# A one-core decoder layer: query and key stacks of the first four batches moved in two pieces, FFN weight sums moved from ScalarE to VectorE

**Profiler page.** One profiled execution on the slowest core, in us unless ns is written; L12 is line 12 of the kernel. 1 busy time (PEld: TensorE's weight loads), 2 busy tenths in 40 slices (PEclk: granted clock), 3 DMA queues, 4 the chain that ended last, 5 costly groups with the idle time before them and its releaser, 6 DMA issues.

```text
span 171.6 us, 3864 instructions
## 1 busy us (share of the span) xinstructions
PE 156.7 (91%) x1457; PEld 129.8 (76%) x1457; DVE 107.6 (63%) x303; ACT 79.5 (46%) x175; POOL 66.0 (38%) x68
## 2 busy tenths in 40 slices
PE   7988989529999999999986999999999999899993
PEld 2446969429786878778865779888888997799993
DVE  0699973406656756757784437986688749946821
ACT  1215647691354443544444354444334988139400
POOL 3343599850009999999930000111111106000000
PEclk9999999975999999999999999999999999999999
DMA  5999579999939865333200000000000000010021
GB/s 139 312 370 372 212 177 219 225 216 221 223 74 301 204 207 152 130 133 133 125 9 0 4 0 0 0 6 0 0 0 2 4 0 0 4 37 26 17 83 54
DMA packets 9050, 18.82 MB, mean 110 GB/s; under 512 B 1572, under 2 KB 5988, under 8 KB 8776
## 3 DMA queue, kind: packets, MB, share of 16 engines
q1 hardware_dynamic: 8296, 17.61, 37.4%
q10 hardware_dynamic: 704, 0.90, 1.9%
q0 software_dynamic: 32, 0.07, 0.1%
HBM read 12.15 MB, written 0.92 MB: 76 GB/s over the span
## 4 chain that ended last, share of the span: by engine, by line
PE 68%; DVE 15%; DMA 8%; SPq 4%; ACT 2%; issue 2%; POOL 1%; DVEq 0%
PE bank L938 10%; PE bank L954 9%; PE bank L1024 9%; PE bank L1223 8%; PE bank L1165 6%; PE bank L1208 6%; DMA k_st<-part_s 5%; PE bank L1056 5%; SPq L273 4%; PE bank L1046 4%; PE bank L1035 3%; DMA x_s<-x 3%; PE bank L1064 2%; DVE stats L593 2%; PE bank L1071 2%
## 5 line engine op out<-in xcount | busy, mean ns | idle before, releaser
L454 ACT ACTIVATE pt_s<-bank 112x448 f32<-112x448 f32 x32 | 17.3, 545 | 23.3 <-PE bank L1046 23.2
L715 DVE TENSOR_REDUCE nmax<-bank 112x4 f32<-112x448 f32 x32 | 19.3, 620 | 9.2 <-PE bank L1035 8.8
L371 POOL TENSOR_TENSOR x_s<-x_s,b_s 112x256 f32<-112x256 f32 x8 | 5.8, 727 | 44.9 <-DVE x_s L794 44.9
L1024 PE MATMUL bank<-k_st,q_st 96*112 96x112 bf16 x128 | 13.3, 230 | 4.9 <-DMA k_st<-part_s 4.5
L1024 PEld LDWEIGHTS bank<-k_st,q_st 96*112 96x112 bf16 x128 | 10.6, 140 | 8.1 <-issue 5.9
L593 DVE BATCH_NORM_STATS2 stats<-x_s 112x6 f32<-112x256 f32 x24 | 9.6, 421 | 6.2 <-DMA x_s<-x 5.6
L1056 PE MATMUL bank<-pt_s,v_s 112*17 112x112 f32 x256 | 12.4, 265 | 0.7
L313 POOL TENSOR_SCALAR low_s<-w_s,thr 128x512 f32<-128x512 f32 x8 | 12.5, 1564 | 0.2 <-POOL thr L357 0.2
L314 POOL TENSOR_SCALAR w_s<-w_s,thr 128x512 f32<-128x512 f32 x8 | 12.5, 1565 | 0.0
L1165 PE MATMUL bank<-p2t_s,ctx_r 125*128 125x112 f32 x96 | 12.0, 275 | 0.0
L1024 PE MATMUL bank<-q_st,k_st 96*112 96x112 bf16 x128 | 11.8, 215 | 0.0
(11 more groups left out here) (120 smaller groups left out, 371.3 us busy)
## 6 DMA issues: line engine op xcount, KB each, us to landing
ctx_t<-ctx_cols SPq DMA_DIRECT2D x4, 750.0 KB, 18.7
ctx_r<-ctx_rows SPq DMA_DIRECT2D x4, 750.0 KB
q_st<-part_s SPq DMA_DIRECT2D x12, 224.0 KB, 5.8
k_st<-part_s SPq DMA_DIRECT2D x12, 224.0 KB, 8.6
w_s<-w_t SPq DMA_DIRECT2D x2, 1024.0 KB, 10.9
x_s<-x SPq DMA_DIRECT2D x2, 448.0 KB, 6.1
out<-x_s SPq DMA_DIRECT2D x8, 112.0 KB, 1.8
wqkv_s<-w_qkv ACTq DMA_DIRECT2D x3, 256.0 KB, 7.1
```

The source lines that it names most:

```text
L454: act.activation(pt_s[:, g % 2, :, :], banks[2 + g % 2][0:S, 0:GH * S].rearrange("p (h s) -> p h s", h=GH), ACT.Exp, scale=DH ** -0.5).the ...
L715: dve.tensor_reduce(nmax[:, b % 2, GH * g:GH * g + GH], banks[score_bank(b, g)][0:S, 0:GH * S].rearrange("p (h s) -> p h s", h=GH), AX.X, ...
L1024: pe.matmul(banks[bank][0:S, S * i:S * i + S], left[:, half, GH * g + i, toks], right[:, half, GH * g + i, toks], start=(i == 0), stop=False)
```

**Timings so far.**

| what | value |
|---|---|
| time, median of 3 | 173.26 us (173.09 to 173.75) |
| profiled execution, its own time | 173.35 us |
| its span in the profile | 171.6 us |
| TensorE busy | 156.7 us, 91% of the span |
| VectorE busy | 107.6 us, 63% |
| ScalarE busy | 79.5 us, 46% |
| GpSimd busy | 66.0 us, 38% |
| chain that ended last, TensorE's share | 68% |
| the same chain, DMA's share | 8% |
| DMA | 9,050 packets, 18.82 MB |

**Task.**

```python
# x (8,112,256), ctx (8,375,256), all float32
x = x + self_attention(layernorm(x))      # 16 heads of 16, w_qkv (256,768), w_out (256,256), banded mask
x = x + cross_attention(layernorm(x), ctx)  # one head of 256, Wq, Wk, Wv
x = x + ffn(layernorm(x))                 # 256 -> 1024 -> gelu -> 256, ternary weights

def _ternary(w):
    scale = jnp.maximum(jnp.mean(jnp.abs(w)), 1e-08)
    w_t = jnp.clip(jnp.round(w / scale), -1.0, 1.0)
    return w + jax.lax.stop_gradient(w_t - w)
```

**Modification.** The stacks of half 0 are laid out as two units of two batches, each copied by its own 12 DMAs (112 KB each) with its own semaphore; half 1 stays one unit of 12 DMAs (224 KB each). TensorE waits for unit 0 before batch 0, for unit 1 before batch 2 and for the last before batch 4. The sums of absolute FFN weights become four reductions on VectorE, one ahead of each remainder of half 1. GpSimd forms the third parts of half 1 ahead of its bias adds. The scores of batch 0 start in banks 2 and 3, and several waits of TensorE (the cross-attention weights, the clearing of the values' bank, the last remainder) move from before batch 0 to the place of first need. The inverse-root steps of the layer norms (`root_guess`, `newton_step`, `norm_rows(0)`) get other places in VectorE's order.

```diff
 HT = HB * S
+QT = HT // 2
 NG, GH = 4, 4
...
             wh_s = sb("wh_s", [P, 3, KD, D], F32R, first)
-            part0_s = sb("part0_s", [P, 2, PARTS, KD, HT], BF16, first)
+            part0_s = sb("part0_s", [P, 2, PARTS, 2, KD, QT], BF16, first)
             rest_s = sb("rest_s", [P, 2, HT], F32, first)
...
         with ExitStack() as early:
-            q_st = sb("q_st", [QK, HALVES, NH, HT], BF16, early)
-            k_st = sb("k_st", [QK, HALVES, NH, HT], BF16, early)
+            q_st0 = sb("q_st0", [QK, 2, NH, QT], BF16, early)
+            k_st0 = sb("k_st0", [QK, 2, NH, QT], BF16, early)
+            q_st1 = sb("q_st1", [QK, NH, HT], BF16, early)
+            k_st1 = sb("k_st1", [QK, NH, HT], BF16, early)
             with ExitStack() as proj:
...
-        part_s = (part0_s, part1_s)
+        UNITS = ((0, 0), (0, 1), (1, None))
+        def part(n, j):
+            h, side, m = n // 4, n % 4 // 2, n % 2
+            if h == 0:
+                return part0_s[:, side, j, :, m, :]
+            return quarters(part1_s[:, side, j, m, :])
+        def quarters(ap):
+            return ap.rearrange("p (a t) -> p a t", a=2)
...
             "xnp_ok xnt_ok qkp_ok p1_ok r1_ok p2_ok p3_ok vp_ok v_ok xb_ok")
-        qk_ld = sems("qk_ld0 qk_ld1")
+        qk_ld = sems("qk_ld0 qk_ld1 qk_ld2")
         wa_p, wa_ok, ws_ok, wsp_ok, thr_sum, thr_mean, thr_ok, low_ok, tern_ok = sems(
...
-            return g % 2 if b else g
+            return g % 2 if b else (2, 3, 0, 1)[g]
...
-            def stack(h, side):
+            def stack(unit, side):
+                h, a = UNITS[unit]
                 sp.wait_ge(p3_ok, 4 * h + 2 * side + 2)
-                for c, part in enumerate((Q_PARTS, K_PARTS)[side]):
-                    sp.dma_start((q_st, k_st)[side][c:QK:COPIES, h].rearrange("p h t -> p (h t)"),
-                                 part_s[h][:, side, part].rearrange("p k t -> p (k t)")).then_inc(qk_ld[h], 16)
-
-            for h in range(HALVES):
+                for c, j in enumerate((Q_PARTS, K_PARTS)[side]):
+                    if h == 0:
+                        dst, src = (q_st0, k_st0)[side][c:QK:COPIES, a], part0_s[:, side, j, a]
+                    else:
+                        dst, src = (q_st1, k_st1)[side][c:QK:COPIES], part1_s[:, side, j]
+                    sp.dma_start(dst.rearrange("p h t -> p (h t)"),
+                                 src.rearrange("p k t -> p (k t)")).then_inc(qk_ld[unit], 16)
+            for unit in range(len(UNITS)):
                 for side in range(2):
-                    stack(h, side)
+                    stack(unit, side)
...
                 pool.wait_ge(p2_ok, n + 1)
-                pool.tensor_tensor(part_s[n // 4][:, n % 4 // 2, 2, n % 2, :], rest_s[:, n % 2],
-                                   part_s[n // 4][:, n % 4 // 2, 1, n % 2, :], ALU.subtract).then_inc(p3_ok, 1)
+                pool.tensor_tensor(part(n, 2), quarters(rest_s[:, n % 2]), part(n, 1), ALU.subtract).then_inc(p3_ok, 1)
...
                 third_part(n)
+            for n in range(4, 8):
+                third_part(n)
             pool.wait_ge(ld_c, 16 * 4)
             pool.wait_ge(xn_ok, B)
             for b in range(B):
                 pool.tensor_tensor(x_s[:, b, :], x_s[:, b, :], bout_s[:], ALU.add).then_inc(xb_ok, 1)
-            for n in range(4, 8):
-                third_part(n)
...
                 act.wait_ge(qkp_ok, n + 1)
-                act.activation(part_s[n // 4][:, n % 4 // 2, 0, n % 2, :], banks[QK_BANK[n % 4]][:, 0:HT], ACT.Identity,
+                act.activation(part(n, 0), quarters(banks[QK_BANK[n % 4]][:, 0:HT]), ACT.Identity,
                                bias=bqk_s[:, n % 4:n % 4 + 1]).then_inc(p1_ok, 1)
             def second_part(n):
                 act.wait_ge(r1_ok, n + 1)
-                act.copy(part_s[n // 4][:, n % 4 // 2, 1, n % 2, :], rest_s[:, n % 2]).then_inc(p2_ok, 1)
+                act.copy(part(n, 1), quarters(rest_s[:, n % 2])).then_inc(p2_ok, 1)
...
-            def weight_sum(i, k):
-
-                act.wait_ge(ld_w[i], 16)
-                n = KD * F // 2
-                w = (w1_s, w2_s)[i]
-                after(act, ws_ok, KD * i + k)
-                act.activation(low_s[:].rearrange("p a b -> p (a b)"), w[:].rearrange("p a b -> p (a b)")[:, n * k:n * k + n],
-                               ACT.Abs, accum_out=wsum[:, i, k:k + 1]).then_inc(ws_ok, 1)
-
             def shift_out(b):
...
-            for i in range(2):
-                for k in range(KD):
-                    weight_sum(i, k)
             for b in range(B):
...
                 after(dve, p3_ok, n - 1)
-                dve.scalar_tensor_tensor(rest_s[:, n % 2], banks[QK_BANK[n % 4]][:, 0:HT],
-                                         bqk_s[:, n % 4:n % 4 + 1], part_s[n // 4][:, n % 4 // 2, 0, n % 2, :],
+                dve.scalar_tensor_tensor(quarters(rest_s[:, n % 2]), quarters(banks[QK_BANK[n % 4]][:, 0:HT]),
+                                         bqk_s[:, n % 4:n % 4 + 1], part(n, 0),
                                          ALU.add, ALU.subtract).then_inc(r1_ok, 1)
...
                                       xnh_t[:, k, HT * h:HT * h + HT].bitcast(F32), ALU.subtract).then_inc(xnl_ok, 1)
+            def weight_sum(i, k):
+                dve.wait_ge(ld_w[i], 16)
+                n = KD * F // 2
+                w = (w1_s, w2_s)[i]
+                dve.tensor_reduce(wsum[:, i, k:k + 1], w[:].rearrange("p a b -> p (a b)")[:, n * k:n * k + n],
+                                  AX.X, ALU.add, apply_absolute_value=True).then_inc(ws_ok, 1)
...
             for n in range(4, 8):
+                weight_sum(*divmod(n - 4, KD))
                 remainder(n)
...
                 row_max(b, 0)
+                if b == B - 2:
+                    root_guess(1, 0)
                 row_max(b, 1)
                 if b == 2:
                     weight_totals()
-                if b == B - 1:
-                    newton_step(1, 0, 0)
                 if b >= 2:
                     divide(b - 2)
+                if b == B - 2:
+                    newton_step(1, 0, 0)
+                if b == B - 1:
+                    newton_step(1, 0, 2)
                 row_max(b, 2)
-                if b == B - 1:
-                    newton_step(1, 0, 1)
                 if b >= 2:
                     heads_low(b - 2)
+                if b == B - 1:
+                    dve.wait_ge(root_ok, 10 * (HALVES + 1))
+                    norm_rows(0)
                 row_max(b, 3)
...
                 if b == B - 2:
-                    root_guess(1, 0)
-                if b == B - 1:
-                    newton_step(1, 0, 2)
-                    dve.wait_ge(root_ok, 10 * (HALVES + 1))
-                    norm_rows(0)
+                    newton_step(1, 0, 1)
...
             root_guess(2, 1)
+            ffn_hidden(0, 3)
             newton_step(2, 1, 0)
-            ffn_hidden(0, 3)
-            newton_step(2, 1, 1)
             ffn_high(0, 6)
             ffn_hidden(0, 5)
             ffn_hidden(0, 6)
+            newton_step(2, 1, 1)
             ffn_hidden(0, 7)
...
                 value_rows(b)
-            clear_values_bank()
-            pe.wait_ge(r1_ok, 8)
-
+            q_sides, k_sides = (q_st0, q_st1), (k_st0, k_st1)
+            def of_head(side, b, head):
+                if b < HB:
+                    return side[0][:, b // 2, head, S * (b % 2):S * (b % 2) + S]
+                return side[1][:, head, S * (b - HB):S * (b - HB) + S]
             def pairs(bank, left, right, b, g):
-                half, toks = b // HB, slice(S * (b % HB), S * (b % HB) + S)
                 for i in range(GH):
-                    pe.matmul(banks[bank][0:S, S * i:S * i + S], left[:, half, GH * g + i, toks],
-                              right[:, half, GH * g + i, toks], start=(i == 0), stop=False)
+                    pe.matmul(banks[bank][0:S, S * i:S * i + S], of_head(left, b, GH * g + i),
+                              of_head(right, b, GH * g + i), start=(i == 0), stop=False)
             def scores(b, g):
-                if b == 1 and g < 2:
-                    pe.wait_ge(max_ok, g + 1)
-                elif b:
+                if b == 0:
+                    if g < 2:
+                        pe.wait_ge(r1_ok, 5 + g)
+                    else:
+                        pe.wait_ge(wa_ok, KD)
+                elif b == 1 and g < 2:
+                    pe.wait_ge(max_ok, g + 3)
+                else:
                     pe.wait_ge(max_ok, NG * b + g - 1)
-                pairs(score_bank(b, g), q_st, k_st, b, g)
+                pairs(score_bank(b, g), q_sides, k_sides, b, g)
                 heads = banks[score_bank(b, g)][0:S, 0:GH * S].rearrange("p (h s) -> p h s", h=GH)
...
                 after(pe, exp_ok, NG * b + g - 1)
-                pairs(2 + g % 2, k_st, q_st, b, g)
+                pairs(2 + g % 2, k_sides, q_sides, b, g)
                 if g == 0:
...
```

(9 more changed lines are left out.)

**Estimate beforehand.** The prediction took the stack DMAs of half 0 to bound the kernel where the change acts, with TensorE idle before 37.50 us. Its sum was 173.3 - 8 + 1.2 - 0.5 = 166.0 us, range 163.5 to 169.8 us.

**Outcome.** New time over old: 0.9557, so faster.

The changed kernel takes 165.22 us (median of 4 executions, 165.15 to 166.42) against 173.18 us for the kernel before on the same chip. The ratio is 0.9557, with a 95% interval of 0.9521 to 0.9593. The profiled execution took 165.19 us, with a span of 163.4 us against 171.6 us: 8.2 us less.

A forecast was written before the change was run, and what follows sets the result against it.

The forecast's parts named there:

- an earlier start of the scores: Before batch 0 on TensorE: halving the copies that batch 0 waits for removes some 5.3 us of wait.
- The copies of the first two batches land near 32 us: Query and key copies ahead of batch 0: about 9 us of transfers from 23 us on, landing near 32 us.
- The rival: Copies of half 0: half-length packets take as long as whole ones, unit 0 lands near 36 us, about 174.5 us; slower 0.05.
- The clock, 2.7 us: Batch 0's slot on TensorE, 37.5 to 43.7 us: the full clock comes back and shrinks it by about 2.7 us.
- The pair of rows that the prediction named: TensorE's value matmuls: six said to take 1.30 us at half clock and 0.89 us at full clock.
- 1.2 us taken back for waits at batches 2 and 4 and for the cross-attention weights: TensorE: waits at batches 2 and 4 and scores waiting for cross-attention weights add 1.2 us to the forecast.
- VectorE's weight sums cost nothing: On VectorE: the weight sums fit where it waited for ScalarE and GpSimd, at no cost.
- Time won ahead of the chain should reach the end: From 43.70 us the chain is almost all TensorE, so time won ahead of it should reach the end.
- the moved inverse roots give 0.5 us: End of attention: the earlier inverse roots give back about 0.5 us.

**Why the prediction was right, and where it was not.**

The prediction said 166.0 us, 7.3 us less than the 173.3 it started from; the kernel takes 165.22 us, 8.0 us less than before. Its mechanism was right: an earlier start of the scores and a full clock behind it. That the number is so near is in part luck, since several of its terms were off, in both directions.

**The main cause.** TensorE had to wait until the query and key copies of the first four batches were done, and now waits for those of two batches: its first score matmul starts at 31.91 us instead of 37.53. With the first half's copies put back in one unit and the rest of the change kept, it starts at 37.39 us and the kernel takes 173.67 us. The idle stretch had also halved TensorE's granted clock until 43.7 us. The prediction had both; it put the earlier start at 5.3 us, and it is 5.6.

**The copies of the first two batches land near 32 us: right, for a reason that was off.** The prediction reckoned 9 us of transfers from 23 us on. In fact the queue was no longer full: the DMA engines' share fell from 1.09 to 0.62, and what bounds the copies is SyncE's 0.64 us for each issue. Those of the first two batches are issued by 29.16 us and land some 2.3 us later. The rival, that a half packet takes as long as a whole one, is refuted: at the 146 ns that a packet of 1,792 bytes took in the full queue, packets of 896 bytes could have moved only 107 GB/s, and they moved 178, at 50 ns each. The Trainium skill, "DMA: Bandwidth & Descriptors", section "Why small descriptors are slow (HBM only)", says that copies from SBUF to SBUF are spared the loss that small descriptors bring; this trace agrees for packets of 896 bytes, as far as 178 GB/s show it; a full queue of them was not measured.

**The clock, 2.7 us: right in kind, a little too large.** With the old wait filled by matmuls on unused data, batch 0's slot, from its first score to that of batch 1, took 3.7 us instead of 6.2, so the full clock is worth 2.5 us there. The pair of rows that the prediction named does not give its 2.7: the 0.89 us are six matmuls of the output projection, and 0.89 against 1.30 would take 1.9 us off 6.2. The twelve value matmuls themselves took 1.42 us in the changed kernel instead of 2.60. In the changed kernel the slot shrank by only 1.8 us, as 0.4 us are lost on the copy of the cross-attention weights and 0.2 us on the clearing of the values' bank, which now stands in the slot.

**1.2 us taken back for waits at batches 2 and 4 and for the cross-attention weights: too much.** Only the last of the three occurred, with the 0.4 us above. The lead over the kernel before was 7.45 us at batch 1 and 7.50 us at batch 5.

**VectorE's weight sums cost nothing: not so, and their worth was left out.** They cost the 0.4 us above: with them the copy of the cross-attention weights starts at 32.35 us, with the sums back on ScalarE at 31.24 us, and batch 0 ends at 35.01 us instead of 35.44. But with the sums back on ScalarE TensorE waits 1.2 us for ScalarE's copy of the first shift, and the kernel took 166.33 to 172.87 us, the more the lower the granted clock was.

**Time won ahead of the chain should reach the end, and the moved inverse roots give 0.5 us: true of the sum, but the two hang together, which the prediction did not have.** With everything changed but the inverse roots of the layer norm, which stay in their old places at the end of attention, batch 5 is still reached 7.5 us earlier, yet the kernel takes 171.81 us, 0.988 of the kernel before instead of 0.956: most of the gain is lost again (the median of ten executions, from 169.50 to 172.51 us). The early start brings VectorE's small operations of the inverse roots under GpSimd's ternary work. Two of them last 1.04 and 1.14 us instead of 0.16, TensorE waits 2.0 and 2.4 us, and its clock is 0.55 and 0.52 in the stretches behind these waits. With GpSimd's second part of that work held until they are over, the same order takes 166.48 us. So the moved inverse roots, for which the prediction booked 0.5 us, are a condition of most of the gain. In the sum the profile shows 0.9 us for them (the lead grows from 7.5 us at batch 5 to 8.4 us at the first normalized row), and 0.2 us are lost again in the feed-forward layer. The sum as measured is 5.6 for the start, 2.5 for the clock, 0.6 lost again in batch 0's slot, 0.9 for the inverse roots and 0.2 lost in the feed-forward layer: 5.6 + 2.5 - 0.6 + 0.9 - 0.2 = 8.2 us of span. The prediction had 5.3 + 2.7 - 1.2 + 0.5 = 7.3 us.

The Trainium skill, "SBUF — State Buffer", section "Who interferes with whom", says that a VectorE instruction with two SBUF inputs contends with a GpSimd instruction that reads SBUF, that the shared pair of ports is an exclusive lock, and that the order of issue decides who is blocked. With the inverse roots in their old places the trace agrees for GpSimd's tensor_tensor: the held operations end 0.02 us after it. Against GpSimd's tensor_scalar of 1.56 us the lock did not last as long as the instruction: it started at 79.10 us, and VectorE's operation, started at 79.18 us, ended at 79.81; there the measurement decides.

What stays open: how much the earlier place of GpSimd's third parts, the banks of batch 0 and the later waits of TensorE bring one by one. With the split and the moved sums alone batch 0 started at 34.20 us, so together these three bring the remaining 2.3 us of the start. The order of the inverse roots in the feed-forward layer was not tried apart.

**What to carry to other kernels.**

Where an engine waits for a group of DMAs whose queue is full, copy what the first consumer needs first, with its own semaphore; smaller pieces pay as long as the issues, 0.64 us each here, keep ahead of the consumer. Before counting on a lead, follow it to the next chain between engines: a schedule that moves against another engine's fixed work meets it elsewhere, and waits of 2.0 and 2.4 us then cost more than their length here, because TensorE's clock fell to about half behind them. A change in several parts can be worth more than the sum of its parts: here the split alone had a median of 172.50 us (169.85 to 176.58, ratio 0.987), the rest without the split 173.67 (1.002), and both together 165.22 (0.956).

**What the runs showed of the hardware.**

- VectorE's two-input operations on 112x4 numbers lasted 0.16 us alone. When they met GpSimd's tensor_tensor on 128x512 they lasted up to 1.19 us and ended 0.01 to 0.02 us after it. When they met the start of its tensor_scalar they lasted up to 0.63 us and ended 0.7 us after that start. A one-input operation that met a tensor_scalar a full us after its start, in the kernel before, lasted 0.57 us and ended 0.03 us after it.
- TensorE's clock can fall behind waits of 0.6 and 1.2 us, and not in each execution: it was 0.73 and 0.82 in the two stretches behind them with the old wait filled by matmuls, and 1.00 behind the same waits in the kernel before. The kernel with the filled wait took either 171.2 to 171.4 us or 172.5 to 173.0 us, with a mean granted clock of 1.0 or 0.99.
- Worked out from the GB/s and the busy share of the DMA engines, the copies of queries and keys moved 214 to 227 GB/s with a full queue of 1,792-byte packets at 146 ns each, and 178 GB/s, bound by their issues, with 896-byte packets at 50 ns each.
